# B and C of a state-space layer: one projection with the depthwise taps applied by ScalarE and VectorE, in place of four folded projections on TensorE

### Which function is being tuned?

```python
zxbcdt = x @ in_proj_w                      # x: (32, 248, 128), in_proj_w: (128, 644)
z   = zxbcdt[..., :256]
xBC = zxbcdt[..., 256:640]                  # 256 channels of x, 64 of B, 64 of C
dt  = zxbcdt[..., 640:]
xBC_c = lax.conv_general_dilated(xBC.transpose(0, 2, 1), conv_w, window_strides=(1,),
                                 padding=[(3, 0)], feature_group_count=384, ...)   # 4 taps, depthwise
xBC = silu(xBC_c.transpose(0, 2, 1) + conv_b)
xs, Bm, Cm = xBC[..., :256], xBC[..., 256:320], xBC[..., 320:384]
...
h   = dec_t * h + dtx_t * B_t               # scan over the tokens
y_t = h . C_t
```

### What was edited?

The BC chunk is projected once (one product, three matmuls) with the plain weights into PSUM bank 3. ScalarE multiplies it by the last tap and adds the bias into a buffer in SBUF (`bc_begin`), VectorE adds the three shifted taps from PSUM to that buffer in three dependent operations (`bc_taps`), and ScalarE applies SiLU to the sum (`bc_silu`). The order of the chunks on TensorE becomes BC, x0, x1, z0, z1. On VectorE the taps stand behind the first decayed scores and ahead of the second norm, the choice of experts and the rest of dt. The folded weights shrink from 384 to 256 columns for each tap; the taps of B and C are loaded by one more small transfer.

```diff
-        chunks = (("z", 0, 3), ("x", 0, 2), ("x", 1, 2), ("z", 1, 3), ("bc", 2, 3))
+        chunks = (("x", 0, 2), ("x", 1, 2), ("z", 0, 3), ("z", 1, 3))
...
-                    last = nc.vector.tensor_tensor(w_tap[:, k, :], w_in[:, DI:DI + 384], cwv[:, k, :],
+                    last = nc.vector.tensor_tensor(w_tap[:, k, :], w_in[:, DI:DI + 256], cwv[:, k, 0:256],
                                                    ALU.mult)
...
+                def bc_projection(b):
+                    later(pe, S.ip_used, 4 * b)
+                    product(psum[:, 3, 0:UT], [v[:, 512:640] for v in w_in2],
+                            [v[:, :, PADL:] for v in hnT2[b % 2]], True, True).then_inc(S.bc_psum, 1)
...
-                    if b is not None: dt_projection(b, t); projection(b, 0, None)
+                    if b is not None: dt_projection(b, t); bc_projection(b)
                     if a is not None: x_transposes(a)
-                    if b is not None: projection(b, 1, d)
+                    if b is not None: projection(b, 0, d)
...
-                    if b is not None: projection(b, 2, None); projection(b, 3, None); x_rows(b)
+                    if b is not None: projection(b, 1, None); projection(b, 2, None); x_rows(b)
                     if d is not None: shared_up(d, b)
                     if c is not None: mix(c, 1)
-                    if b is not None: projection(b, 4, d)
+                    if b is not None: projection(b, 3, d)
                     if c is not None: output(c)
...
+                def bc_begin(b):
+                    act.wait_ge(S.bc_psum, b + 1)
+                    later(act, S.bct_ready, b)
+                    nc.scalar.activation(bc_sum.rearrange("p b t -> p (b t)"), psum[:, 3, 0:UT], ACT.Identity,
+                                         scale=cw_bc[:, KC - 1:KC], bias=cb[:, 2:3]).then_inc(S.bc_begun, 1)
+
+                def bc_silu(b):
+                    act.wait_ge(S.bc_used, b + 1)
+                    i = bc_sum.rearrange("p b t -> p (b t)")
+                    nc.scalar.activation(BT[b % 2], i[0:64, :], ACT.Silu)
+                    nc.scalar.activation(CT[b % 2], i[64:128, :], ACT.Silu).then_inc(S.bct_ready, 1)
...
+                    if b is not None: bc_begin(b)
+                    if a is not None: x_copy(a)
                     if b is not None: silu(b, 0)
-                    if a is not None: x_copy(a)
-                    if b is not None: silu(b, 1)
                     if d is not None: stage(d)
+                    if b is not None: bc_silu(b)
                     if a is not None: tanh(a)
...
+                def bc_taps(b):
+                    dve.wait_ge(S.bc_begun, b + 1)
+                    u = psum[:, 3, 0:UT].rearrange("p (b t) -> p b t", b=2)
+                    for back in range(1, KC):
+                        o = bc_sum[:, :, back:]
+                        last = V.scalar_tensor_tensor(o, u[:, :, 0:L - back], cw_bc[:, KC - 1 - back:KC - back], o,
+                                                      ALU.mult, ALU.add)
+                        if back < KC - 1:
+                            own(last)
+                    last.then_inc(S.bc_used, 1)
...
                     if c is not None: decayed_scores(c, 0)
+                    if b is not None: bc_taps(b)
                     if d is not None: normed(d)
                     if m is not None: choose(m)
                     if b is not None: dt_rest(b)
```

More of the change, by code:

```diff
@@ L138, in audio_tower @@
         cb = sb("cb", [128, 3])
+        cw_bc = sb("cw_bc", [128, KC])
         dtb = sb("dtb", [CH, NH])
@@ L187, in audio_tower @@
         LG = sb("LG", [CH, NCH * E])
-        ARENA = 31770
+        ARENA = 31762
         arena_at = nc.sbuf_base
@@ L237, in audio_tower @@
         w_in = take(F, 644)
-        w_tap = take(F, KC, 384)
+        w_tap = take(F, KC, 256)
         iota_i = take(128, E).bitcast(i32)
@@ L287, in audio_tower @@
         w_in2 = take_pair("w_in", [F, 644])
-        w_tap2 = take_pair("w_tap", [F, KC, 384])
+        w_tap2 = take_pair("w_tap", [F, KC, 256])
         hnT2 = [take_pair(f"hnT{q}", [128, 2, L + PADL]) for q in range(2)]
@@ L292, in audio_tower @@
         hhT = take(128, UT)
+        bc_sum = take(128, 2, L)
         SH = take(128, 2, UT)
@@ L390, in _ @@
                 for dst, src in ((w_in, in_proj), (cw, rows(conv_w, 128)), (cb[:, :], conv_b),
+                                 (cw_bc[:, :], conv_w[256 * KC:384 * KC].rearrange("(p k) -> p k", k=KC)),
                                  (dtb[:, :], rows(dt_bias, CH)), (a_log[:, :], rows(A_log, CH)),
@@ L443, in _ @@
                                         base=0, pattern=[[-1, CH]], channel_multiplier=1)
-                pool.wait_ge(ld_ssm, 16 * 9)
+                pool.wait_ge(ld_ssm, 16 * 10)
                 link(pool, pool_step, nc.gpsimd.tensor_tensor(a_neg[:, 0, :], euler[0:CH, 0:NH], a_log[:, :],
@@ L460, in _ @@
                 nc.scalar.activation(wnorm, wsq, ACT.Sqrt).then_inc(wnorm_ready, 1)
-                act.wait_ge(ld_ssm, 16 * 9)
+                act.wait_ge(ld_ssm, 16 * 10)
                 act.wait_ge(folded, 1)
@@ L493, in _ @@
                 last.then_inc(row_squares_ready, 1)
-                dve.wait_ge(ld_ssm, 16 * 9)
+                dve.wait_ge(ld_ssm, 16 * 10)
                 cwv = cw.rearrange("p (c k) -> p k c", k=KC)
                 for k in range(KC):
-                    last = nc.vector.tensor_tensor(w_tap[:, k, :], w_in[:, DI:DI + 384], cwv[:, k, :],
+                    last = nc.vector.tensor_tensor(w_tap[:, k, :], w_in[:, DI:DI + 256], cwv[:, k, 0:256],
                                                    ALU.mult)
@@ L523, in audio_tower @@
                  "stats_ready rstd_ready hn_ready hnT_psum hnT_ready pd_ready dtu_ready ip_ready ip_used "
-                 "nab_ready exp_ready dt_ready dec_ready px_ready xd_ready g_ready pb_ready scan_done "
+                 "bc_psum bc_begun bc_used bct_ready nab_ready exp_ready dt_ready dec_ready px_ready xd_ready g_ready pb_ready scan_done "
                  "m_ready y_psum t_ready yg_ready sq_ready sq_summed po_ready pr_ready ms_ready rr_ready "
@@ L653, in projection @@
                     if k == 0:
-                        later(pe, S.ip_used, 5 * b)
-                    if k == 1:
-                        later(pe, S.ip_used, 5 * b - 2)
+                        later(pe, S.ip_used, 4 * b - 2)
                         if d is not None:
                             later(pe, S.up_used, 2 * d - 1)
+                    if k == 1:
+                        pe.wait_ge(S.ip_used, 4 * b + 1)
                     if k == 2:
-                        pe.wait_ge(S.ip_used, 5 * b + 2)
+                        pe.wait_ge(S.bc_used, b + 1)
                     if k == 3:
-                        pe.wait_ge(S.ip_used, 5 * b + 1)
-                    if k == 4:
-                        pe.wait_ge(S.ip_used, 5 * b + 4)
+                        pe.wait_ge(S.ip_used, 4 * b + 3)
                         if d is not None:
@@ L677, in x_rows @@
                 def x_rows(b):
-                    pe.wait_ge(S.ip_used, 5 * b + 3)
+                    pe.wait_ge(S.ip_used, 4 * b + 2)
                     later(pe, S.scan_done, 2 * b)
@@ L693, in scores @@
                         pe.wait_ge(S.m_ready, w)
-                    pe.wait_ge(S.ip_used, 5 * c + 5)
+                    pe.wait_ge(S.bct_ready, c + 1)
                     t0 = n * L
@@ L867, in hnT_copy @@
                     act.wait_ge(S.hnT_psum, a + 1)
-                    later(act, S.ip_ready, 5 * (a - 1))
+                    later(act, S.ip_ready, 4 * (a - 1))
                     nc.scalar.activation(hnT2[a % 2][0][:, :, PADL:],
@@ L873, in silu @@
                 def silu(b, k):
-                    act.wait_ge(S.ip_ready, 5 * b + k + 1)
+                    act.wait_ge(S.ip_ready, 4 * b + k + 1)
                     if k == 0:
@@ L880, in silu @@
                         nc.scalar.activation(Z[b % 2][:, part, :], i, ACT.Silu).then_inc(S.ip_used, 1)
-                    elif what == "x":
+                    else:
                         nc.scalar.activation(XT[b % 2][:, part, :], i, ACT.Silu, bias=cb[:, part:part + 1])\
                             .then_inc(S.ip_used, 1)
[L884 to L887, removed]
+                def bc_begin(b):
[8 more added lines that the diff above has]
+                    nc.scalar.activation(CT[b % 2], i[64:128, :], ACT.Silu).then_inc(S.bct_ready, 1)
                 def square(c, n):
@@ L936, in _ @@
                     if c is not None: square(c, 0)
-                    if b is not None: silu(b, 2); silu(b, 3)
+                    if b is not None: silu(b, 1); silu(b, 2)
                     if d is not None: shared_silu(d)
                     if c is not None: square(c, 1)
-                    if b is not None: silu(b, 4)
+                    if b is not None: silu(b, 3)
                     if d is not None: residual_input(d)
@@ L982, in gate @@
```

(1 more changed line is left out.)

### What did one profiled run look like?

How to read it: one execution, slowest core, us unless ns; L and a number is a source line. 1 busy time by engine, 2 the same in 40 slices (tenths; PEclk the granted TensorE clock), 3 DMA queues, 4 the chain that set the end, 5 groups by cost and what they waited for, 6 DMA issues and landing times. The chain is left out here.

```text
span 1125.4 us, 23313 instructions
## 1 busy us (share of the span) xinstructions
PE 965.3 (86%) x6705; PEld 816.3 (73%) x6706; DVE 740.9 (66%) x2269; ACT 433.0 (38%) x1051; POOL 569.2 (51%) x531
## 2 busy tenths in 40 slices
PE   0499999999999999999875349999999999388887
PEld 0477888888788888878754139989989899256665
DVE  3347778788797878878765415555555555388884
ACT  3122333333333333333221125555555555144443
POOL 3034444566676566677553725555555545243343
PEclk9899999999999999999987659999999999699999
DMA  6400000000000000000003922122222221212331
GB/s 132 103 20 2 9 10 11 26 22 21 17 29 29 28 21 22 17 19 20 19 15 119 291 65 66 54 61 61 58 61 61 62 64 48 73 55 81 93 96 37
DMA packets 76304, 59.02 MB, mean 52 GB/s; under 512 B 19201, under 2 KB 67644, under 8 KB 76113
## 3 DMA queue, kind: packets, MB, share of 16 engines
q1 hardware_dynamic: 67696, 41.88, 14.1%
q0 software_dynamic: 8544, 16.34, 4.4%
HBM read 35.62 MB, written 23.81 MB: 53 GB/s over the span
## 5 line engine op out<-in xcount | busy, mean ns | idle before, releaser
L1378 POOL DMA_INDIRECT y_tokens<-arena x139 | 153.4, 1103 | 155.2 <-DVE arena L1401 131.1
L1365 ACT ACTIVATE arena<-psum,arena 128x128 f32<-128x128 f32 x556 | 159.1, 369 | 140.2 <-PE psum L1339 137.9
L1339 PE MATMUL psum<-arena 128*128 128x128 f32 x1112 | 155.6, 284 | 12.5 <-DVE arena L1393 9.4
L1339 PEld LDWEIGHTS psum<-arena 128*128 128x128 f32 x1112 | 136.9, 194 | 25.1 <-DVE arena L1393 12.8
L1352 PE MATMUL psum<-arena 128*128 x1112 | 147.8, 276 | 0.4 <-ACT arena L1365 0.4
L1008 POOL DMA_INDIRECT x_slots<-arena,idx x128 | 127.5, 996 | 36.0 <-issue 33.9
L1393 DVE COPY arena<-arena 128x644 f32 x139 | 72.3, 520 | 107.3 <-DVE arena L1401 70.5
L1352 PEld LDWEIGHTS psum<-arena 128*128 128x128 f32 x1112 | 136.0, 193 | 0.6 <-issue 0.6
L623 PE MATMUL psum<-arena 128*124 128x128 f32 (+1 forms) x640 | 96.1, 294 | 0.7 <-ACT arena L852 0.7
L623 PEld LDWEIGHTS psum<-arena 128*124 128x124 f32 (+1 forms) x640 | 81.8, 189 | 16.3 <-ACT arena L852 1.1
L603 PE MATMUL psum<-hnT_hi,w_tap_hi 128*128 128x496 f32 x192 | 79.6, 415 | 0.0
(11 more groups left out here) (237 smaller groups left out, 1962.3 us busy)
## 6 DMA issues: line engine op xcount, KB each, us to landing
arena<-x_slots SPq DMA_DIRECT2D x139, 64.5 KB
arena<-y_tokens SPq DMA_DIRECT2D x16, 448.0 KB
arena<-in_x SPq DMA_DIRECT2D x16, 256.0 KB, 2.8
arena<-in_ew SPq DMA_DIRECT2D x1, 4096.0 KB, 14.6
arena<-in_ew SPq DMA_DIRECT2D x16, 256.0 KB, 5.5
out_tokens<-arena SPq DMA_DIRECT2D x16, 224.0 KB
y_tokens<-arena POOLq DMA_INDIRECT x139
x_slots<-zero_src SPq DMA_DIRECT2D x33, 64.5 KB, 2.9
```

The source lines that it names most:

```text
L1339: last = nc.tensor.matmul(psum[:, 2 + b.q % 2, k * 128:(k + 1) * 128], w1_blk[b.q % 4][:, k * 128:(k + 1) * 128], hT[b.q % 2], start=True, ...
L1365: last = nc.scalar.activation(EHT[t.q % 2][:, k * 128:(k + 1) * 128], psum[:, 2 + t.q % 2, k * 128:(k + 1) * 128], ACT.Silu, bias=w1_blk[t ...
L1378: nc.gpsimd.indirect_dma_start(out=y_tokens, out_offset=bass.IndirectOffsetOnAxis(ap=xb[t.q][:, F:F + 1].bitcast(i32), axis=0), in_=YO[t.q ...
```

### How long did it take before?

| | |
|---|---|
| time, median of 3 runs | 1126.35 us (1124.67 to 1128.85) |
| the profiled execution's own time, and its span | 1127.14 us, 1125.4 us |
| mean granted TensorE clock | 0.953 of full speed |
| busy: TensorE matmul / VectorE / ScalarE / GpSimd | 965.3 / 740.9 / 433.0 / 569.2 us |
| idle of ScalarE before L893 (square), waiting for the gate of GpSimd (L985), 60 to 500 us | 50.8 us |

### What was expected?

TensorE looked like the bound, but VectorE ends just as late where work goes. 12 us lost in six steps, less 1 us for folding and 2 to 3 us at the ends: +8.5 us, forecast 1134.5 us (1126 to 1140).

### What happened to the run time?

Run time went up by 2.0%.

| | before | changed |
|---|---|---|
| time, median | 1128.29 us (1124.67 to 1131.84, 10 runs) | 1149.4 us (1147.53 to 1153.72, 9 runs) |
| ratio | | 1.0196, 95% interval 1.0175 to 1.0217 |
| span of the profiled execution | 1125.4 us | 1150.4 us |
| mean granted TensorE clock | 0.953 | 0.941 |

The account below looks back on a forecast made before the run.

Parts of the forecast that it names:

- the nine matmuls taken off TensorE in a step (2.1 us) are worth nothing: Between second mix and output projection: of 2.1 us saved, nearly all (2.0) turns into waiting in each step with a scan.
- steps without a choice cost nothing: VectorE's added operations, about 2.1 us a step, fall into 3.00 us of waiting for GpSimd, with 2.54 us more free.
- a step with a choice loses 2.0 us: VectorE has no idle time between dt and the skip term there, so its chain moves by nearly the full 2 us.
- six steps are hit: Steps with both a choice and a projection (t = 5, 7, ... 15): 6 x 2.0 = 12 us lost.
- the smaller folding gives back 1 us ahead of the pipeline: Ahead of the pipeline, 1 us is taken off the loss for the smaller folding.
- the steps at the two ends give back 2 to 3 us: At the pipeline's two ends, where little of VectorE's chain is there, 2 to 3 us come off the loss.
- The way in which I had thought the kernel could become faster: VectorE's end-of-step chain gives way: a third of 2.1 us kept in 16 steps, choices cost half; about 1119 us.

### Why was the prediction wrong in size?

The kernel went from 1128.3 to 1149.4 us, by 21 us (ratio 1.0196). The main cause is that the three tap operations on VectorE lengthen every second step of the pipeline, the one in which VectorE also chooses experts, from 33.65 to 38.0 us. Of these 4.4 us, 1.95 are the taps, 1.7 come from one operation of 16 columns of VectorE that now meets an addition of GpSimd, and 0.7 come from TensorE's clock, which falls behind the longer wait. Five steps of this kind lose 21.8 us. With the taps cut to one column these steps were 33.7 us long and the kernel took 1123.2 us.

I had forecast 1134.5 us, slower, with a range of 1126 to 1140 (my sum of +8.5 us on 1126.35 gives 1134.9). The direction came out; the loss was between two and three times the forecast. Step by step:

- **That the nine matmuls taken off TensorE in a step (2.1 us) are worth nothing.** Right in the steps t=7 to 15, and shown: with the taps cut to one column they are as long as before, and a wait of 1.43 us for GpSimd's gate (its product with the SiLU of z) stands ahead of the output projection. VectorE's run from the skip term through the norm and the scaling of x to the sum of squares sets the end of the step.
- **That steps without a choice cost nothing.** Right: 33.54 to 33.58 us against 33.57 to 33.58. VectorE had waited 3.00 us for GpSimd there, and 2.54 us more for TensorE.
- **That a step with a choice loses 2.0 us.** This is the term that failed: it lost 4.4 us. The part for the taps alone was right: with the taps behind the rest of dt and TensorE's waits filled with spare matmuls such steps took 35.6 us, 1.95 more than before. What was missing are two things that the added time set off:
  - *The meeting.* The chain of small operations for dt was moved by the taps into GpSimd's add_bias, which adds the bias to the token convolution. One of six operations of the dt chain (line L1098) took 1.88 us instead of 0.17 and ended with add_bias; the six took 2.97 instead of 1.22 us. With add_bias moved away, and VectorE's order kept, they took 1.25 us; with the taps moved behind them, 1.22 us. The Trainium skill, page "SBUF — State Buffer", section "Who interferes with whom", says that a VectorE instruction with two inputs in SBUF contends with a GpSimd instruction that reads SBUF. The traces agree for this addition: both inputs of the long operation lie in SBUF, and the taps, with one input in PSUM, ran beside the same addition for 0.6 us and still took 2.25 us for three. They do not agree for every such pair: beside GpSimd's power of 16 columns (L977, recorded from 330.86 to 333.82), which reads SBUF too, two VectorE operations of 128 columns with both inputs in SBUF (L1236 and L1237, at 333.01 and 333.34) took 0.29 us each, as elsewhere.
  - *The clock.* TensorE waited 3.06 us for the last of the second scans ahead of the x transposes, and behind this wait the granted clock was 0.63 for 4.1 us: partly the lower level, 1.2 GHz. Eight transposes took 1.94 instead of 1.09 us. With this wait filled, the fall came behind the next one, of 2.25 us, ahead of the output projection (16 matmuls in 3.46 instead of 2.01 us), and the time was 1151.1 us, no better. With both filled the clock was 1.00 and the time 1145.8 us. The matmuls that were saved had thus also kept TensorE busy ahead of the output projection. The Trainium skill, page "TensorE: Matmul & The Clock Gate", section "What's actually happening", calls the throttled state the default that activity releases; the traces agree: the clock was 1.00 over a whole step with TensorE's waits filled, and 0.63 behind the wait of 3.06 us.
- **That six steps are hit.** Near: the five of t=7 to 15 by 4.4 us each; at t=5, where GpSimd's scatters are only starting, the meeting did not occur, but the clock fell for 6.8 us (208.5 to 215.5) and stayed low into t=6: 3.0 and 1.7 us.
- **That the smaller folding gives back 1 us ahead of the pipeline.** TensorE's first transposes started 2.8 us earlier (30.65 instead of 33.49 us), but the 40 matmuls of the first convolution took 10.92 us instead of 7.93, and nothing was left at the first norm's transposes (50.48 and 50.32). In two variants of the changed kernel with the same code up to there the 40 matmuls took 7.78 us; why they differ stays open.
- **That the steps at the two ends give back 2 to 3 us.** Wrong in sign. At t=2 TensorE ran at a clock of 0.77 from 77 to 96 us, behind a wait of 2.88 us where before 0.83 had been left: 4.1 us later. The taps are no part of this, since with the taps cut to one column this wait was 2.87 us and the loss the same. It also differs between executions: in the changed kernel and its six variants, all with the same work up to there but for the taps, this step's mean of squares came at 105.8 to 109.8 us, against 105.2 before. At the other end the gain was there without the taps: t=16 and t=17 took 31.75 and 30.55 us instead of 33.71 and 31.18. With them the clock was 0.82 over t=16, where it had been 1.00 without the taps and 0.95 before, and 3.2 us were lost instead.
- **Left out:** behind the pipeline 8.0 us came back in the profiled execution (519.1 to 511.1 us from the last mean of squares to the end), 6 of them in the loop over the expert blocks, whose code is unchanged. All six variants of the changed kernel have 511 to 514 us there. The loop took 296.3 us from its first round to its last before, and 289.4 to 291.6 us in the changed kernel and its variants. Eight rounds take 17.1 us in most of the loop before and 16.6 us after, but the kernel with both waits filled has both. There is only one trace of the kernel before, so that its 519 us may in part be that execution's; why the loop has two paces stays open.

The sum for the profiled execution: 21.8 (five steps with a choice) + 4.7 (t=5 and 6) + 4.1 (t=2) + 3.2 - 0.6 (t=16 and 17) = 33.2, against 33.0 measured at the last step; less 8.0 behind it, 25.0 us, the difference of the spans.

The way in which I had thought the kernel could become faster, that VectorE's chain at the end of the step gives way once TensorE has less to do, did not show: this chain from the skip term to the next projections took 9.4 us after (351.33 to 360.77) and 9.4 us before (334.08 to 343.52), and no variant had a step under 33.5 us from t=7 to t=15.

What stays argued is why the clock fell behind some waits and not behind others. With the taps behind the rest of dt, the same waits of 1.31 and 2.26 us were followed by a fall in two of five steps, and with add_bias moved in four of five.

### What carries over to other kernels?

Read the place of a saving for what ends last there before you count it: TensorE was busy for 99% of a step with a choice, and nine matmuls less were worth nothing there, while VectorE, busy for 89% of it, had no slack to take three operations more. When you add work to an in-order engine, follow the instructions behind it to their new time and look at what runs beside them and who waits for them: 2.3 us of taps cost 4.4. Where a loop keeps TensorE fed without a break, a saving that opens waits in it can cost clock as well; a run with spare matmuls in the waits shows how much.

### What did the runs show of the hardware?

- An operation of VectorE on 16 columns took 1.88 us instead of 0.17 beside a GpSimd addition of 1.30 us. It is recorded 0.5 us earlier than the addition and ends 0.05 us behind it. The whole delay stands in its duration; no idle time is shown ahead of it.
- The granted clock fell behind waits of 2.25 to 3.06 us, not behind every one of them, in steps in which TensorE was otherwise busy without a break, and did not fall in whole steps whose waits were filled to 0.26 and 0.35 us. With the taps cut to one column the clock was 1.00 from 140 to 560 us, with a wait of 1.4 us in each step and one of 2.22 us at t=5. A filled wait moved the fall to the next wait, and the gain was zero until both were filled (1151.1 with one, 1145.8 us with both).
- Taking away the 1.7 us of the meeting alone brought a median of 1147.5 us against 1149.4 us, though the VectorE time was won in all five steps: in four of them the clock then fell for 6.8 us and into the next step, where it had fallen for 3.4 us. With the waits filled it brought 8.8 us (1145.8 to 1137.0).
